# First entry's maxima at the end of the first stage, wide query roping, query folds with the operands exchanged

### What is the reference?

```python
# x = x + attention(layernorm(x), ctx); layers 0, 1 and 3 in this form
q_hk   = (hidden_q @ Wq.T).reshape(B, S, H, K)                 # H 16, K 128
q_big  = rope(einsum('bshk,hkq->bshq', q_hk, w_kc_q))         # 192 wide, halves of 96
kv_r   = rope(kv_c)                                           # 1500 x 64
q_r    = einsum('bshq,hqr->bhsr', q_big, W_qr)
k_r    = einsum('bld,hdr->bhlr', kv_r, W_kr)
attn   = softmax(einsum('bhsr,bhlr->bhsl', q_r, k_r))
ctx_c  = einsum('bhsl,bld->bhsd', attn, kv_r)
out    = einsum('bhsd,hkd->bhsk', ctx_c, w_kc_kv) ... @ Wo.T
# feed-forward of layers 0 and 1: softmax routing over 32 experts, then the experts
rw, sel = softmax(x2d @ gate_w.T), top_k(...)
```

### Which lines change?

The first stage makes the maxima of the first entry at its end, from a copy of that entry's rounded keys laid into the room of a weight that is no longer read; it lets that entry come in the last step but one, and works in the buffers that attention later reads keys and values from, which it loads for entries 0 and 1 itself. Attention starts with the scores, and the four products ahead for entry 1 follow the first two chunks of scores. Query roping is two multiplies of 2 x 448 instead of four of 448, and one addition of 896 instead of a subtraction and an addition of 448 (the sign is in the table). The query fold of the routing stages takes its operands the other way round, 64 x 256 a head, and is then turned by 16 transposes.

```diff
--- before
+++ after
@@ first_queries @@
+    NM, MW, PW = 3, L // 3, 2 * S
+    MP = 2 * (H // 4) * NM
+    FIRST_MAX, LAST = SLOTS - 3, STEPS - 2
-        th, tl = sb("th", [128, 2, L], F32R), sb("tl", [128, 2, L], F32R)
-        kn0 = sb("kn", [KP, 2, KC * DC])
+        th, tl = keys.kh, keys.kl
+        kn0 = keys.v[:, :, :, :].rearrange("p u c d -> p u (c d)")
+        q0 = sb("q0", [128, H // 2, S], F32R)
+        kr0 = [K.Ch[:, n // 2, n % 2, 0:MW] for n in range(NM)]
-        tab = sb("tab", [128, 3, 4, S])
-        prod = sb("prod", [128, 2, 4, HN])
+        tab = sb("tab", [128, 3, 2, 2, S])
+        prod = sb("prod", [128, 2, 2, 2, HN])
+        def pair(k):
+            return {LAST: 0, STEPS - 1: STEPS - 1}.get(k, k + 1)
...
-                        sp.dma_start(kn[k % 2][rows, :, :], nat[rows, k, :, :]).then_inc(kloaded[k % 2].sem, 16)
+                        sp.dma_start(kn[k % 2][rows, :, :], nat[rows, pair(k), :, :]).then_inc(kloaded[k % 2].sem, 16)
...
@@ -438,9 +450,22 @@
                 for k in range(1, STEPS):
                     store(k)
                     store_turned(k)
-                for u in range(2):
-                    sp.wait_ge(stored_v[u].sem, stored_v[u].at(STEPS // 2 * 32))
-                    sp.wait_ge(stored_t[u].sem, stored_t[u].at(STEPS // 2 * 32))
+                    if k == LAST:
+
+                        sp.wait_ge(big.sem, big.at(2 * (QT + QT // 3)))
+                        for z in range(2):
+                            for n in range(NM):
+                                sp.dma_start(kr0[n][64 * z:64 * z + 64, :].bitcast(F32),
+                                             th[0:64, 0, n * MW:(n + 1) * MW].bitcast(F32)).then_inc(keys.krld[0].sem, 16)
+                sp.wait_ge(stored_t[0].sem, stored_t[0].at(STEPS // 2 * 32))
+                sp.wait_ge(keys.krld[0].sem, keys.krld[0].at(2 * NM * 16))
+                keys.load_keys(sp, 0, 0)
+                sp.wait_ge(stored_v[0].sem, stored_v[0].at(STEPS // 2 * 32))
+                keys.load_values(sp, 0, 0)
+                sp.wait_ge(stored_t[1].sem, stored_t[1].at(STEPS // 2 * 32))
+                keys.load_keys(sp, 1, 1)
+                keys.load_values(sp, 1, 1)
+                sp.wait_ge(stored_v[1].sem, stored_v[1].at(STEPS // 2 * 32))
 
             @block.tensor
             def _(pe):
...
                     i, g = s % QT, s // 3
                     if g:
                         pe.wait_ge(kept.sem, kept.at(2 * (g - 1) + y + 1))
-                    pe.wait_ge(qroped.sem, qroped.at(2 * (s + 1)))
+                    pe.wait_ge(qroped.sem, qroped.at(s + 1))
                     for z in range(2):
                         for cols in (slice(0, 64), slice(64, 128)):
 
                 pe.wait_ge(chigh.sem, chigh.at(H + FB // 2))
+                def piece(m):
+
+                    if m == 0:
+                        pe.wait_ge(tlow.sem, tlow.at(TH * STEPS))
+                        pe.wait_ge(keys.krld[0].sem, keys.krld[0].at(2 * NM * 16))
+                        pe.wait_ge(qround.sem, qround.at(1))
+                    if m >= 2:
+                        pe.wait_ge(maxread.sem, maxread.at(m - 1))
+                    z, a, n = m % 2, m // 2 // NM, m // 2 % NM
+                    half = slice(64 * z, 64 * z + 64)
+                    nc.tensor.matmul(pt[0:PW, m % 2, 0:MW], q0[half, 2 * a:2 * a + 2, :].rearrange("p a s -> p (a s)"),
+                                     kr0[n][half, :], start=True, stop=True).then_inc(maxed.sem, 1)
+
+                def pieces(i):
+                    for m in range(2 * i, 2 * i + 2):
+                        piece(m)
+
                 for s in range(SLOTS):
                     large(s)
+                    if s >= FIRST_MAX:
+                        pieces(s - FIRST_MAX)
                     k, r = step_of(s)
                     if k < STEPS:
                         turn(k, r)
@@ -560,7 +604,11 @@
                     if s >= 2:
                         small(s - 2)
                 small(SLOTS - 2)
+                for i in range(3, 5):
+                    pieces(i)
                 small(SLOTS - 1)
+                for i in range(5, MP // 2):
+                    pieces(i)
 
             @block.vector
             def _(dve):
@@ -591,11 +639,13 @@
 
                 def rope(s):
                     if s >= 2:
-                        dve.wait_ge(qroped.sem, qroped.at(2 * (s - 1)))
-                    for z, t in ((0, 0), (0, 3), (1, 1), (1, 2)):
+                        dve.wait_ge(qroped.sem, qroped.at(s - 1))
+                    for z in range(2):
                         dve.wait_ge(big.sem, big.at(2 * s + z + 1))
-                        nc.vector.tensor_tensor(by_batch(prod[:, s % 2, t, :]), by_batch(bank[:, s % 2 * 2 + z, 0:HN]),
-                                                tab[:, s % 3, t, None, :].to_broadcast([128, NB, S]), ALU.mult).then_inc(bigs.sem, 1)
+                        shape = [128, 2, NB, S]
+                        nc.vector.tensor_tensor(prod[:, s % 2, z, :, :].rearrange("p t (b s) -> p t b s", s=S),
+                                                by_batch(bank[:, s % 2 * 2 + z, 0:HN])[:, None, :, :].to_broadcast(shape),
+                                                tab[:, s % 3, z, :, None, :].to_broadcast(shape), ALU.mult).then_inc(bigs.sem, 1)
 
                 def fold_low_part(h):
                     dve.wait_ge(chigh.sem, chigh.at(h + 1))
@@ -626,9 +676,17 @@
                 for r in range(TH):
                     low(0, r)
                 add(1)
+                def maximum(m):
+                    dve.wait_ge(maxed.sem, maxed.at(m + 1))
+                    at = m % 2 * (MP // 2) + m // 2
+                    nc.vector.tensor_reduce(K.mx_first[:, at:at + 1], pt[0:PW, m % 2, 0:MW], AX.X, ALU.max).then_inc(maxread.sem, 1)
+
                 dve.wait_ge(qtabled.sem, qtabled.at(16))
                 for s in range(SLOTS):
                     rope(s)
+                    if s >= FIRST_MAX:
+                        for m in range(2 * (s - FIRST_MAX), 2 * (s - FIRST_MAX) + 2):
+                            maximum(m)
                     k, r = step_of(s)
                     if k < STEPS:
                         low(k, r)
@@ -637,6 +695,8 @@
                             cosine(k + 1)
                         if r == 1:
                             add(k + 1)
+                for m in range(6, MP):
+                    maximum(m)
 
             @block.gpsimd
             def _(pool):
@@ -652,9 +712,9 @@
                             pool.wait_ge(made.sem, made.at(g + 1))
                         else:
                             pool.wait_ge(begun.sem, begun.at(2 * g + 1 + j // 2))
-                    pool.wait_ge(bigs.sem, bigs.at(4 * s + 4))
-                    for z, op in ((0, ALU.subtract), (1, ALU.add)):
-                        nc.gpsimd.tensor_tensor(q[s % 4][:, z, :], prod[:, s % 2, 2 * z, :], prod[:, s % 2, 2 * z + 1, :], op).then_inc(qroped.sem, 1)
+
+                    pool.wait_ge(bigs.sem, bigs.at(2 * s + 2))
+                    nc.gpsimd.tensor_tensor(q[s % 4], prod[:, s % 2, 0, :, :], prod[:, s % 2, 1, :, :], ALU.add).then_inc(qroped.sem, 1)
 
                 pool.wait_ge(tabled.sem, tabled.at(64))
                 sine(0)
@@ -728,6 +788,9 @@
                         keep((s - 2) // 3)
                     if r == 2 and k + 1 < STEPS:
                         keep_values(k + 1)
+                    if s == FIRST_MAX - 2:
+                        act.wait_ge(kept.sem, kept.at(QT - QT // 3))
+                        nc.scalar.copy(q0[:, :, :], qT[:, :, 0:S]).then_inc(qround.sem, 1)
                 keep(SLOTS // 3 - 1)
         norm.end()
     for c, n in ((xturned, XB), (xhigh, XB), (xlow, XB), (folded, H + FB + 4), (chigh, H + FB // 2), (unfolded, H + FB // 2 + 4), (made, SLOTS // 3),
@@ Keys @@
         self.v = sb("v", [KP, 2, KC, DC], F32)
+        self.more = lambda: sb("kr", [128, 2, L])
         self.krld, self.kld, self.vld = ([K.count(f"at_{n}{u}") for u in range(2)] for n in ("krld", "kld", "vld"))
 
     def half(self, sp, part, rows, b, u, landed):
@@ attend @@
+                    keys.load_first(sp)
+                else:
+
+                    keys.load_rounded(sp, 1, 1)
                 loops(sp, step)
 
             @block.gpsimd
@@ -1002,13 +1070,15 @@
                         piece(0, 0, 0, m)
                     pe.wait_ge(qkept.sem, qkept.at(NA))
                 else:
-                    for m in range(MP):
-                        piece(0, 0, 0, m)
                     pe.wait_ge(cleared.sem, cleared.at(1))
                 rows(0, 0)
                 pe.wait_ge(const.sem, const.at(8))
-                for m in range(AHEAD):
-                    piece(1, 1, 0, m)
+                def ahead():
+                    for m in range(AHEAD):
+                        piece(1, 1, 0, m)
+
+                if make_queries:
+                    ahead()
 
                 def step(b, u, j):
```

(108 more changed lines are left out.)

2 lines of the change are left out of this document (1 added, 1 removed).

### What does the profiler show before the change?

How to read it: one execution, slowest core, us unless ns; L and a number is a source line. 1 busy time by engine, 2 the same in 40 slices (tenths; PEclk the granted TensorE clock), 3 DMA queues, 4 the chain that set the end, 5 groups by cost and what they waited for, 6 DMA issues and landing times. The chain is left out here.

```text
span 2514.4 us, 41908 instructions
## 1 busy us (share of the span) xinstructions
PE 2338.0 (93%) x14344; PEld 1624.6 (65%) x14344; DVE 1772.2 (70%) x2942; ACT 967.9 (38%) x1332; POOL 1467.8 (58%) x854
## 2 busy tenths in 40 slices
PE   6979999999899998899999999997879799999995
PEld 5645555556899986555555578996567555555563
DVE  6866777773499997577777535994888467777726
ACT  3213444443333332344444423332421244444425
POOL 3646898986155553388888903551200079888850
PEclk9988999999899998899999988998789799999997
DMA  7553535341644333244435153431110433444400
GB/s 256 198 153 92 121 88 122 91 110 49 198 123 125 101 109 98 60 111 98 116 89 121 35 176 100 118 107 42 51 56 1 92 85 95 112 101 103 99 26 15
DMA packets 113418, 254.16 MB, mean 101 GB/s; under 512 B 45334, under 2 KB 68358, under 8 KB 111968
## 3 DMA queue, kind: packets, MB, share of 16 engines
q1 hardware_dynamic: 113312, 252.76, 37.9%
HBM read 228.36 MB, written 24.35 MB: 101 GB/s over the span
## 5 line engine op out<-in xcount | busy, mean ns | idle before, releaser
L1110 DVE TENSOR_REDUCE at_mx<-at_pm 112x1 f32<-112x500 f32 x1152 | 722.5, 668 | 300.2 <-PE at_pm L915 299.3
L890 POOL TENSOR_TENSOR at_pp<-at_p 125x896 f32<-125x896 f32 x288 | 632.8, 2198 | 180.5 <-ACT at_p L1086 180.4
L1086 ACT ACTIVATE at_p<-at_sc 125x896 f32<-125x896 f32 x576 | 498.1, 916 | 606.0 <-PE at_sc L949 605.8
L960 PE MATMUL at_cx<-at_p,keys_v 125*64 125x448 f32 x2304 | 495.7, 551 | 0.0
L897 POOL TENSOR_TENSOR at_pp<-at_pp 125x896 f32<-125x896 f32 x192 | 405.8, 2114 | 11.5
L915 PE MATMUL at_pm<-keys_kr,at_qr 64*112 64x500 f32 x1152 | 292.8, 455 | 26.8 <-DVE at_mx L1110 18.3
L915 PEld LDWEIGHTS at_pm<-keys_kr,at_qr 64*112 64x112 f32 x1152 | 141.5, 175 | 225.6 <-DVE at_mx L1110 164.2
L960 PEld LDWEIGHTS at_cx<-at_p,keys_v 125*64 125x64 f32 x2304 | 140.2, 136 | 209.3 <-issue 170.6
L1949 POOL TENSOR_TENSOR ex_al<-ex_a,ex_ah 128x896 fp32r<-128x896 f32 x64 | 137.7, 2152 | 218.8 <-ACT ex_ah L1922 218.8
L940 PE MATMUL at_sc<-at_qh,keys_kh 64*125 64x448 f32 x1152 | 221.8, 371 | 0.0
L949 PE MATMUL at_sc<-at_shift,at_pick 64*125 64x448 f32 x1152 | 218.9, 366 | 0.0
(11 more groups left out here) (323 smaller groups left out, 3771.9 us busy)
## 6 DMA issues: line engine op xcount, KB each, us to landing
keys_kr<-keys_turned_high SPq DMA_DIRECT2D x96, 375.0 KB, 8.9
keys_kh<-keys_turned_high SPq DMA_DIRECT2D x96, 375.0 KB, 5.1
keys_kl<-keys_turned_low SPq DMA_DIRECT2D x96, 375.0 KB, 7.2
keys_v<-keys_roped SPq DMA_DIRECT2D x48, 375.0 KB
ex_cx<-choice SPq DMA_DIRECT2D x32, 336.0 KB, 4.8
ex_cx<-choice SPq DMA_DIRECT2D x32, 224.0 KB, 4.3
ex_cx<-choice SPq DMA_DIRECT2D x16, 448.0 KB, 4.4
w_f<-in_Wg SPq DMA_DIRECT2D x32, 192.0 KB, 2.9
```

The lines of the kernel that those rows point to most:

```text
L890: nc.gpsimd.tensor_tensor(pp[:, slot, :, :], p[:, 2 * i % SLOTS, :, :], p[:, (2 * i + 1) % SLOTS, :, :], ALU.add).then_inc(paired.sem, 1)
L960: last = nc.tensor.matmul(cx[64 * z:64 * z + 64, 0, 0:W], v[:, u, c, :], p[:, c % SLOTS, z, :], start=c == 0, stop=c == KC - 1)
L1086: nc.scalar.activation(p[:, c % SLOTS, :, :], sc[0:KP, c % 2, :, 0:W], ACT.Exp).then_inc(exped.sem, 1)
L1110: nc.vector.tensor_reduce(mx3[:, u, at:at + 1], pm[0:PW, m % 2, 0:MW], AX.X, ALU.max).then_inc(maxread.sem, 1)
```

### How fast was the old version?

| | |
|---|---|
| time, median of 3 runs | 2521.71 us (2517.33 to 2522.88) |
| the profiled execution | 2516.21 us |
| its span | 2514.4 us |
| PE, DVE, POOL, ACT busy | 93%, 70%, 58%, 38% of the span |
| DMA | 254.16 MB, mean 101 GB/s |
| first stage | to 171 us |
| second routing stage | to 1528 us |

### What was predicted before the run?

It saw TensorE and VectorE taking turns at attention's opening, nothing else having work, and the routing folds as what matters. Handover 11.5, roping 2, folds 5 and 1.5 sum to 20 us: 2521.7 to about 2502 us, range 2495 to 2512.

### Faster or slower?

The kernel now needs 0.78% less time.

| | before | after |
|---|---|---|
| time, median | 2521.03 us (4 runs) | 2502.06 us (2492.66 to 2505.05, 4 runs) |
| the profiled execution | 2516.21 us | 2492.66 us |
| its span | 2514.4 us | 2490.8 us |

The kernel after takes 0.9922 of the time before, 95% interval 0.9906 to 0.9938: 19.7 us less by this ratio, 19.0 us by the medians. Six further runs of it, beside the last experiments, gave 0.9937 (0.9912 to 0.9961), which is 15.9 us. The profiled execution is the fastest of its four, so the two traces stand 23.6 us apart, more than the medians.

The account below looks back on a forecast made before the run.

Parts of the forecast that it names:

- Attention's opening: Handover from first stage to attention: first score 26 us earlier, less about 3.4 us given back, 22.6 us gained.
- four products put behind it: Attention's opening: the second entry's four products ahead come behind the first score and give back about 3.4 us.
- 28 products: Attention's opening before the change: 28 products and the shift rows before the first score, 23.4 us, at most 0.84 each.
- The first stage was said to grow by about 11 us: End of the first stage: taking on the first entry's 24 products adds about 11 us; handover net 11.5 us gained.
- ten of 24 products hidden in slots and waits: First stage: six fit its last slots, four fill the wait for the last roped query, fourteen follow the last small product.
- Roping: Query roping in the first stage: two wide multiplies save some 0.15 us in each of 24 slots, counted as 2 us.
- The GpSimd part stays about the same: Query roping in the first stage: GpSimd's share of the work was expected to stay about the same.
- The rival in which wide multiplies are slower per element: Query roping: 48 wide multiplies add 25 us, time about 2529 us; slower by over 0.2% had chance 0.03.
- The 1630 ns: Average of an 896-element multiply elsewhere in this kernel, against 1.10 us for two narrow ones; the rival's price.
- The folds: Query folds of the routing stages: 5 us gained in the second routing stage, 1.5 us in the first.
- the 9 us for the new fold with its turns: Second routing stage: new query fold with 16 transposes expected at 9 us against 14 us, so 5 us gained.
- the clock still low: Second routing stage: assumption under which the new fold with its transposes was put at 9 us.

Follow-up runs that it names:

- the last experiments: Kernel after with all 24 products of the first entry's maxima behind the last small product, 0.9929; kernel after with four products ahead back before the first scores, 0.9949.

### Why was the prediction right, and in which terms it was not?

The prediction said 2502 us and 20 us of gain; 2502.06 us and 19.7 us were measured. Two parts of the change carry the gain, about half each. Making the first entry's maxima at the end of the first stage, alone, took 0.9962 of the time before (0.9947 to 0.9976), 9.6 us less. The exchanged query folds alone gave 0.9967 (0.9953 to 0.9982), 8.3 us less. Their intervals overlap, so which is larger isn't shown. Wide roping alone gave 1.0 (0.999 to 1.0011). The prediction had 11.5, 6.5 and 2 us for the three. The mechanism of the first two was right, except for the terms named below; that the sum fits to within 1 us is luck, because its terms missed in opposite directions, and six further runs of the same kernel put the whole gain at 15.9 us.

- Attention's opening was put at 22.6 us of gain: the first score 26 us earlier, less 3.4 us for four products put behind it. The first score did start 25.8 us earlier after the stage's opening (3.8 us against 29.6). But where the second of the 16 entries gets its shift rows, which its scores need, only 20.1 us are left (34.8 us after the opening against 54.9). The term that was mis-sized is what is given back: 5.7 us, not 3.4. Of this, 4.1 us is a wrong count. Not 28 products but 30 stood before the first score, and six of them, not four, went behind it: from the first pair of scores to the second it is 9.0 us now, with ten products between them, and was 4.9 us with four. The other 1.6 us is the clock, which the prediction left out: the second pair of scores ran at full clock before and runs at 0.50 to 0.56 now, and the third pair follows 5.1 us behind it where it followed 3.5 us behind. With the six products put back in front, the first score started 6 us later and the second entry came only 0.4 us later: 4.0 and 1.6 us came back in these two places. The Trainium skill, in "TensorE: Matmul & The Clock Gate", section "HAM oscillation — how this bites in real kernels", describes a clock that falls while TensorE waits for a transfer, so that the work behind the wait starts at the low rate. The trace before agrees at the opening of attention: TensorE stood idle from 169.9 to 177.4 us, and the granted clock was 0.82 from 172 to 174 us and 0.50 after. The trace after shows a fall with no such wait: 1.00 from 188 to 190 us and 0.52 from 190 to 192, while TensorE took turns with VectorE and was busy for 1.6 of each 2 us.
- The first stage was said to grow by about 11 us, with ten of 24 products hidden in slots and waits. Fourteen stand at the end and take 10.4 us. With the maxima moved alone, attention opened 10.5 us later, 1.3 us of it a later start of the stage's first large product. With none of the 24 hidden it opened 6.4 us later than in the kernel after, of which some 5 us is the ten products. This step held in the traces; the whole times don't show those 5 us.
- Roping was put at 2 us. Taken alone it moved the time by nothing that the runs resolve, and the stage's end by 0.5 to 2 us. That wide multiplies save little was right, 53.3 us against 50.3 for all of them. "The GpSimd part stays about the same" held for its length (2.1 us for one addition of 896, 2.2 for two of 448) but left out who waits for it, and that is the step that missed: one addition of 896 holds VectorE's cosine multiply for 1.6 us where one of 448 held it for 0.6, which costs VectorE 3.9 us and eats the 3.0 saved. The rival in which wide multiplies are slower per element fell: a wide one took 1080 ns for 896 elements out of PSUM. The 1630 ns it leaned on are the mean of 64 multiplies of which the shortest took 1.09 us. One that took 1.93 us was issued 0.3 us behind a GpSimd subtraction of 1.30 us and ended 0.9 us after it. So that mean held the same wait for GpSimd already, and it was read as the price of the width.
- The folds were put at 5 us and 1.5 us and gave 6.5 and 1.8. The term that was mis-sized is the 9 us for the new fold with its turns, priced with "the clock still low": they took 7.4 us. The new form starts at 0.50 and is at 0.84 on average from 2.2 to 5.2 us after its start, while the old form stayed at 0.50 for all of its 15.75 us. In the first routing stage, at full clock throughout, the form alone is worth about 2 us (7.65 against 5.7), so about 4.6 of the 6.5 us are the clock.

### What carries over to other kernels?

Work that two engines do in turns, with everybody else waiting, costs its whole length at the opening of a stage; put into the tail of the stage before, it is partly hidden, and the rest still costs its time (10.4 us for fourteen products here), so count the tail's length first. When work moves behind something, count in the code how much moves, and look at the clock of what follows: of the 25.8 us by which the first score came forward, 4.1 us went to six products behind it and 1.6 us to a second pair of scores at low clock. A first instruction that starts earlier is worth only what is left of it at the next point that both kernels share. Before GpSimd operations are merged, look at what VectorE starts behind them: the longer one is a longer wait. And before a mean is taken as the price of a form, look at its shortest instance.

### What did the runs show of the hardware that was not expected?

- In the second routing stage the granted clock was 1.00 while TensorE made products of 32 columns (1506.64 to 1511.25 us in the kernel before), and it fell to 0.50 as the query fold began, in either form. With 128 x 128 by 64-column fp32 products it stayed at 0.50 to the fold's end, TensorE being busy for 15.2 of 15.75 us. With the same fold as 64-row results by 256 columns it was 0.51 for 3.2 us and 1.00 for the 4.7 us after. All three traces with the old fold and all five with the exchanged one agree. In the first routing stage the same old products ran at 1.00 for all of their 7.65 us. In these rows, being back to back did not bring the clock back; why the two forms differ isn't shown. The Trainium skill, in "TensorE: Matmul & The Clock Gate", section "What's actually happening", has the clock gate set by how busy TensorE has been recently; the old fold, nearly always busy and at 0.50, doesn't bear that out, and the measurement decides.
- A VectorE multiply of two SBUF operands takes 1.76 us alone, 2.40 us when it is issued 0.4 us behind the start of a GpSimd addition of 448 elements and 3.34 us behind one of 896: it waits until that addition ends. The Trainium skill says so in "SBUF — State Buffer", section "SBUF: two separate sides": the port pair that the two engines share is an exclusive lock, held for a whole instruction. The traces agree: in all four such places of the kernel with wide roping the multiply ended 1.6 us after the GpSimd addition. The roping multiplies, which read PSUM, took 1080 ns with GpSimd busy beside them.
